# Mixer of a three-layer macaron kernel in a new order, with five dummy matmuls round the first turn of its second LayerNorm

**Profile.** How to read it: one execution, slowest core, us unless ns; L and a number is a source line. 1 busy time by engine, 2 the same in 40 slices (tenths; PEclk the granted TensorE clock), 3 DMA queues, 4 the chain that set the end, 5 groups by cost and what they waited for, 6 DMA issues and landing times. The chain is left out here.

```text
span 314.5 us, 6747 instructions; the slowest of 8 cores (312.2 to 314.5 us)
## 1 busy us (share of the span) xinstructions
PE 292.3 (93%) x2682; PEld 160.2 (51%) x2682; DVE 211.7 (67%) x493; ACT 207.4 (66%) x379; POOL 96.2 (31%) x145
## 2 busy tenths in 40 slices
PE   5899988889999999999998998889999998999995
PEld 3638744322323454677784755433233254577775
DVE  6696585798887054886665665499898225787564
ACT  2185125588888837999853222578888963999890
POOL 6126236898984012121222041401010001022111
PEclk9997999999999999999999999999999999999999
DMA  4218910000000000000000000000000000000001
GB/s 121 40 32 216 282 38 2 2 0 2 0 3 0 2 2 1 2 0 2 2 0 3 0 2 4 0 0 2 2 1 2 0 3 0 2 0 2 3 2 33
DMA packets 11666, 6.39 MB, mean 20 GB/s; under 512 B 3146, under 2 KB 10612, under 8 KB 11636
## 3 DMA queue, kind: packets, MB, share of 16 engines
q1 hardware_dynamic: 11636, 5.97, 7.5%
HBM read 5.70 MB, written 0.26 MB: 19 GB/s over the span
## 5 line engine op out<-in xcount | busy, mean ns | idle before, releaser
L1075 DVE TENSOR_REDUCE s_mx<-s_raw 128x2 f32<-128x1024 f32 x64 | 75.1, 1220 | 9.9 <-PE s_raw L1257 9.9
L1161 ACT ACTIVATE s_prob<-s_low 128x512 f32<-128x512 f32 x128 | 67.5, 604 | 5.3 <-PE s_low L1290 4.8
L1601 ACT ACTIVATE e_h_hi<-e_hid,m_b 128x512 bf16<-128x512 f32 x64 | 49.4, 772 | 7.3 <-PE e_hid L1629 6.3
L1505 DVE TENSOR_TENSOR e_h_lo<-e_h_full,e_h_hi 128x512 bf16<-128x512 f32 x50 | 34.1, 691 | 26.2 <-ACT e_h_full L1610 25.9
L1610 ACT ACTIVATE e_h_full<-e_hid,m_b 128x512 f32<-128x512 f32 x64 | 49.5, 773 | 0.0
L1644 PE MATMUL e_yps<-m_w_hi,e_h_hi 128*128 128x128 bf16 x232 | 41.6, 219 | 0.0
L1646 PE MATMUL e_yps<-m_w_hi,e_h_lo 128*128 128x128 bf16 x232 | 41.5, 219 | 0.0
L1645 PE MATMUL e_yps<-m_w_lo,e_h_hi 128*128 128x128 bf16 x232 | 41.5, 219 | 0.0
L1290 PE MATMUL s_low<-s_q,s_k 32*128 32x512 bf16 x128 | 38.2, 380 | 2.3 <-ACT s_q L1151 2.2
L1689 POOL TENSOR_TENSOR e_h_lo<-e_h_full,e_h_hi 128x512 bf16<-128x512 f32 x14 | 16.2, 1158 | 70.1 <-ACT e_h_full L1610 70.1
L1310 PE MATMUL s_av<-s_prob,m_v_wide 128*32 128x256 f32 x448 | 35.7, 390 | 0.2
(11 more groups left out here) (379 smaller groups left out, 539.0 us busy)
## 6 DMA issues: line engine op xcount, KB each, us to landing
w_raw<-in_L_ffn_W SPq DMA_DIRECT2D x16, 256.0 KB, 5.9
m_x<-in_L_attn_x SPq DMA_DIRECT2D x1, 256.0 KB, 2.9
mx_phases<-in_L_attn_pos_phases SPq DMA_DIRECT2D x1, 256.0 KB, 3.6
out_x<-m_x SPq DMA_DIRECT2D x1, 256.0 KB, 2.5
m_w_g<-in_L_attn_Wg SPq DMA_DIRECT2D x1, 128.0 KB, 3.1
mx_w_raw<-in_L_ffn_weight SPq DMA_DIRECT2D x1, 64.0 KB, 2.6
m_w_pv<-in_L_attn_Wpv SPq DMA_DIRECT2D x1, 64.0 KB, 3.3
m_w_mk<-in_L_attn_Wk SPq DMA_DIRECT2D x1, 64.0 KB, 3.0
```

What stands on the lines that cost most here:

```text
L1075: dve.tensor_reduce(mx[:, i, h:h + 2], raw[raw_turn(m) % 2][:, :, :], AX.X, ALU.max, negate=True)\
L1161: act.activation(prob[:, prob_slot(g, i) + first + place, :], low[low_turn(m, place) % 3][:, :], ACT.Exp)\
L1505: dve.tensor_tensor(h_lo[:, e % SETS, c, :], h_full[:, c, :], h_hi[:, e % SETS, c, :], ALU.subtract)\
L1601: act.activation(h_hi[:, e % SETS, c, :], hid[n % 4][:, :], ACT.Gelu_apprx_tanh, bias=m.b1[:, e, c:c + 1])
```

**Timings so far.**

| | before |
|---|---|
| device time, median of 3 runs | 317.01 us (316.76 to 317.3) |
| the profiled execution's own time | 316.42 us |
| its span, slowest core | 314.5 us (cores 312.2 to 314.5) |
| mean granted TensorE clock | 0.995 on all cores |
| busy PE, VectorE, ScalarE, GpSimd | 292.3, 211.7, 207.4, 96.2 us |
| mixer, from the start to the next stage's first instruction | 0 to 49.0 us |

**Task.**

```python
x = L0_attn_x
x = x + 0.5 * _L0_ffn_ref(_layernorm(x, axis=-1), ...)
x = x + _L0_attn_ref(_layernorm(x, axis=-1), ...)
x = x + 0.5 * _L0_ffn_ref(_layernorm(x, axis=-1), ...)
...
# _L0_attn_ref, the mixer
pos_values = x @ Wpv + bpv
pos_mem_cos = jnp.cumsum(pos_cos * pos_values, axis=1)
pos_mem_sin = jnp.cumsum(pos_sin * pos_values, axis=1)
pos_ret = (pos_cos * pos_mem_cos + pos_sin * pos_mem_sin) / sqrtD
key_ph = jnp.tanh(x @ Wk + bk) * jnp.pi
key_cos, key_sin = (jnp.cos(key_ph), jnp.sin(key_ph))
kv_values = x @ Wkv + bkv
gate_in = jnp.concatenate([x, x_shifted], axis=-1)
gh = jax.nn.gelu(gate_in @ Wg1 + bg1, approximate=False)
value_gates = jax.nn.sigmoid(gh @ Wg2 + bg2)
kv_mem_cos = jnp.cumsum(kc_s * kv_values * value_gates, axis=1)
kv_mem_sin = jnp.cumsum(ks_s * kv_values * value_gates, axis=1)
gate_cumsum = jnp.maximum(jnp.cumsum(value_gates, axis=1), 1.0)
kv_ret = (key_cos * kv_mem_cos + key_sin * kv_mem_sin) / (jnp.sqrt(gate_cumsum) * sqrtD)
bh = jax.nn.gelu(x @ Wb1 + bb1, approximate=False)
bw = jax.nn.softmax(bh @ Wb2 + bb2, axis=-1)
blended = bw[..., 0:1] * pos_ret + bw[..., 1:2] * kv_ret
...
return x + ln @ Wo + bo
```

**Change tried.** The position tables are made with tokens on the partitions, straight from the loaded phases, so that the phases are no longer turned, and the positions' cumulative sums are products of TensorE with the triangular matrix `causal` and with ones (sums over earlier tiles by GpSimd) in the place of two scans and a turned_sum. The angle's steps stand between the two halves of LayerNorm u, whose products for the gate and the keys start by pairs. ScalarE loads the Gelu table early, and a Silu call in a one-column tile comes ahead of the Sin and Tanh calls. The gate's weights go from VectorE to GpSimd. TensorE's list is reordered, with three dummy matmuls ahead of u's first turn and two behind it; the dummies ahead of bl are 3 and 3 where they were 5, 2 and 6. Declarations, loads and the remaining helpers are left out below.

```diff
+            def gate_weights():
+                pool.wait_ge(gate_loaded.sem, gate_loaded.at())
+                pool.wait_ge(ones_done.sem, ones_done.at())
+                pool.tensor_scalar(m.w_g2[:, :], m.ones[:, 0:P], wg2[:, 0:1], None, ALU.mult).then_inc(gate_w_done.sem, 1)
+                pool.tensor_scalar(m.half_bg2[:, :], bg2[:, :], 0.5, None, ALU.mult).then_inc(gate_w_done.sem, 1)
...
+            def tile_sums(n, sums, src):
+                pool.wait_ge(pos_in.sem, pos_in.at(n + 1))
+                pool.tensor_tensor(sums[:, 0, :], src[:, 0:D], src[:, D:2 * D], ALU.add).then_inc(pos_tiles.sem, 1)
+                pool.wait_ge(pos_tiles.sem, pos_tiles.at(2 * n + 1))
+                pool.tensor_tensor(sums[:, 1, :], sums[:, 0, :], src[:, 2 * D:3 * D], ALU.add).then_inc(pos_tiles.sem, 1)
+            def gate_root():
+                pool.wait_ge(gm_done.sem, gm_done.at())
                 pool.tensor_tensor(gp[:, :], gm[:, :], m.half_pow[:, :], ALU.pow).then_inc(gp_done.sem, 1)
-                pool.wait_ge(gp_done.sem, gp_done.at())
-                pool.tensor_tensor(w1g[:, :], w1[:, :], gp[:, :], ALU.mult).then_inc(w1g_done.sem, 1)
...
             inverse_root("u")
+            gate_weights()
+            clear_rows(pool, m, zeroed)
+            tile_sums(0, sin_sums, sin_in)
+            tile_sums(1, cos_sums, cos_in)
+            add_norm()
+            gate_root()
             pool.wait_ge(v_zero.sem, v_zero.at())
             pool.memset(m.v_wide[:, :, :, DH:DH + 1], 1.0).then_inc(v_one.sem, 1)
-            add_norm()
...
             select_rows(pool, m, zeroed, selected)
-            key_weight()
             inverse_root("bl")
...
-                dve.wait_ge(phases_ps.sem, phases_ps.at())
-                dve.tensor_scalar(magic_turns[:, :], phase_bank[:, :], float(1 / (2 * np.pi)), MAGIC,
+                dve.wait_ge(phase_loaded.sem, phase_loaded.at())
+                dve.tensor_scalar(magic_turns[:, :], phase_row, float(1 / (2 * np.pi)), MAGIC,
                                   ALU.mult, ALU.add).then_inc(angle_done.sem, 1)
...
+                dve.wait_ge(pv_ps.sem, pv_ps.at())
+                for n, (dst, table) in enumerate(((sin_in, m.pos_sin), (cos_in, m.pos_cos))):
+                    dve.wait_ge(tables.sem, tables.at(n + 1))
+                    dve.tensor_tensor(dst[:, :], pv_bank[:, :], table[:, :], ALU.mult).then_inc(pos_in.sem, 1)
+            def gated_values():
+                dve.wait_ge(gate_done.sem, gate_done.at())
+                dve.tensor_scalar(gate_plus[:, :], gate[:, :], 1.0, None, ALU.add).then_inc(gate_plus_done.sem, 1)
                 dve.wait_ge(mixer_loaded.sem, mixer_loaded.at())
-                dve.wait_ge(pv_ps.sem, pv_ps.at())
-                for n, (dst, table) in enumerate(((cos_in, m.pos_cos), (sin_in, m.pos_sin))):
-                    dve.wait_ge(tables.sem, tables.at() if n == 0 else tables.at(1))
-                    dve.scalar_tensor_tensor(out=dst[:, :], in0=pv_bank[:, :], scalar=m.b_pv[:, 0:1], in1=table[:, :],
-                                             op0=ALU.add, op1=ALU.mult).then_inc(pos_in.sem, 1)
+                dve.wait_ge(kv_ps.sem, kv_ps.at())
+                dve.wait_ge(gate_plus_done.sem, gate_plus_done.at())
+                dve.scalar_tensor_tensor(out=kvg[:, :], in0=value_bank[:, :], scalar=m.b_kv[:, 0:1], in1=gate_plus[:, :],
+                                         op0=ALU.add, op1=ALU.mult).then_inc(kvg_done.sem, 1)
+            def key_size():
+                dve.wait_ge(kt_done.sem, kt_done.at())
+                dve.scalar_tensor_tensor(out=kt_size[:, :], in0=kt[:, :], scalar=-1.0, in1=kt[:, :],
+                                         op0=ALU.mult, op1=ALU.max).then_inc(kabs_done.sem, 1)
+            def key_input(n):
+                dst, table = ((key_in_s, m.key_sin), (key_in_c, m.key_cos))[n]
+                dve.wait_ge(kvg_done.sem, kvg_done.at())
+                dve.wait_ge(key_done.sem, key_done.at(n + 1))
+                dve.tensor_tensor(dst[:, :], kvg[:, :], table[:, 0:S], ALU.mult).then_inc(key_in.sem, 1)
...
+            def position_product(n):
+                dst, table = ((pos_s, m.pos_sin), (pos_c, m.pos_cos))[n]
+                dve.wait_ge(pos_mem_ps.sem, pos_mem_ps.at(n + 1))
+                dve.tensor_tensor(dst[:, :], x_bank[n][:, :], table[:, :], ALU.mult).then_inc(pos_mul.sem, 1)
+            def position_sum():
+                dve.wait_ge(pos_mul.sem, pos_mul.at())
+                dve.tensor_tensor(pos_all[:, :, :].rearrange("p t d -> p (t d)"), pos_s[:, :], pos_c[:, :], ALU.add)\
+                    .then_inc(pos_all_done.sem, 1)
+            def key_weight():
+                dve.wait_ge(gp_done.sem, gp_done.at())
+                dve.wait_ge(scal_done.sem, scal_done.at())
+                dve.tensor_tensor(w1g[:, :], w1[:, :], gp[:, :], ALU.mult).then_inc(w1g_done.sem, 1)
...
             norm_apply("a", row_tile, z, (2, 3))
             ternary_sum()
             whole_turns()
-            norm_stats("u", x_tile, ffn_ps["a"])
-            norm_apply("u", x_tile, u, range(NT))
-            angle_parts()
-            gate_weights()
+            pair_stats("u", 0, x_tile, ffn_ps["a"])
+            angle_part(0)
+            norm_apply("u", x_tile, u, (0, 1))
+            pair_stats("u", 1, x_tile, ffn_ps["a"])
+            angle_part(1)
+            norm_apply("u", x_tile, u, (2, 3))
+            angle_part(2)
+            angle_bounds()
             dve.wait_ge(cols_ps.sem, cols_ps.at())
             dve.tensor_copy(m.max_rows[:, :], small_bank[:, 1:2]).then_inc(cols_done.sem, 1)
-            position_memory()
+            position_inputs()
             gated_values()
-            key_retrieval()
+            key_size()
+            key_input(0)
+            key_input(1)
+            gate_ones()
+            key_memory(0)
+            key_memory(1)
+            gate_bound()
+            key_products()
+            position_product(0)
+            position_product(1)
+            branch_weights()
+            position_sum()
+            key_weight()
             norm_stats("bl", u_tile, bl_done, blend)
             norm_apply("bl", u_tile, z, range(NT))
             linear_weights()
             act.wait_ge(w_loaded.sem, w_loaded.at())
             act.activation(w_abs[:, :], w_raw[:, :], ACT.Abs, accum_out=w_row[:, 0:1]).then_inc(abs_done.sem, 1)
+            act.wait_ge(constants.sem, constants.at())
+            act.activation(warm[:, 0:1], m.half_pi[:, :], ACT.Gelu)
             turned("a", turn_bank)
             turned("u", turn_bank)
-            act.wait_ge(constants.sem, constants.at())
-            act.activation(warm[:, 0:1], m.half_pi[:, :], ACT.Sin)
             for c, pair in enumerate(PAIRS):
                 act.wait_ge(z_done["u"].sem, z_done["u"].at(2 * c + 2))
                 act.activation(m.x[:, pair, :], tile3(x_bank[c][:, 0:HALF], 2), ACT.Copy).then_inc(x1_done.sem, 1)
+            act.wait_ge(mixer_loaded.sem, mixer_loaded.at())
+            act.wait_ge(gh_ps.sem, gh_ps.at())
+            act.activation(gh[:, :], w_bank[:, :], ACT.Gelu, bias=m.b_g1[:, 0:1]).then_inc(gh_done.sem, 1)
+            act.activation(warm[:, 1:2], m.half_pi[:, :], ACT.Silu)
             act.wait_ge(angle_done.sem, angle_done.at())
             act.activation(m.pos_sin[:, :], angle[:, 3, :], ACT.Sin).then_inc(tables.sem, 1)
             act.wait_ge(size_done.sem, size_done.at())
             act.activation(m.pos_cos[:, :], size[:, :], ACT.Sin, bias=m.half_pi[:, 0:1], scale=-1.0)\
                 .then_inc(tables.sem, 1)
-            act.activation(warm[:, 1:2], m.half_pi[:, :], ACT.Gelu)
-            act.wait_ge(mixer_loaded.sem, mixer_loaded.at())
-            act.wait_ge(gh_ps.sem, gh_ps.at())
-            act.activation(gh[:, :], w_bank[:, :], ACT.Gelu, bias=m.b_g1[:, 0:1]).then_inc(gh_done.sem, 1)
-            act.wait_ge(kt_ps.sem, kt_ps.at())
-            act.activation(kt[:, :], turn_bank[0][:, :], ACT.Tanh, bias=m.b_k[:, 0:1]).then_inc(kt_done.sem, 1)
-            act.wait_ge(bh_ps.sem, bh_ps.at())
-            act.activation(bh[:, :], x_bank[1][0:D // 2, :], ACT.Gelu, bias=m.b_b1[:, 0:1]).then_inc(bh_done.sem, 1)
             act.wait_ge(gate_w_done.sem, gate_w_done.at())
             act.wait_ge(gate_ps.sem, gate_ps.at())
             act.activation(gate[:, :], turn_bank[1][:, :], ACT.Tanh, bias=m.half_bg2[:, 0:1], scale=0.5)\
                 .then_inc(gate_done.sem, 1)
-            act.wait_ge(branch_ps.sem, branch_ps.at())
-            act.activation(gate_col[:, :], small_bank[:, 0:NT], ACT.Tanh, bias=m.half_bg2[:, 0:1], scale=0.5)\
-                .then_inc(gate_col_done.sem, 1)
-            act.activation(branch_col[:, :], small_bank[:, NT:2 * NT], ACT.Tanh, bias=m.half_bb2[:, 0:1], scale=0.5)\
-                .then_inc(branch_done.sem, 1)
+            act.wait_ge(kt_ps.sem, kt_ps.at())
```

(164 more changed lines are left out.)

68 lines of the change are left out of this document (34 added, 34 removed).

**Effect.** Change in run time: +0.99%.

The changed kernel takes 319.64 us (median of 5 runs, 318.17 to 321.72) against 316.76 us (316.42 to 317.3): the ratio is 1.0099, 95% interval 1.0077 to 1.0121. It is slower, where 314.0 us was forecast, and outside the range. Executions in which one die ran at a lower clock throughout, as one of 345.02 us of the kernel before, are left out of the ratios and of the means over executions.

A forecast was written before the change was run, and what follows sets the result against it. The mixer's chain of handovers between engines was taken to bound the kernel; the third LayerNorm's turn 2.4 us earlier plus 0.6 for the second following at once made 3.0 us less, 314.0 us, between 311.6 and 316.6.

The forecast's parts named there:

- the third LayerNorm's turn: End of the mixer's chain: starts at about 38.8 us instead of 41.23, 2.4 us earlier; blending alone would allow 37.
- some 11 us of TensorE's work behind the gate's column: From the gate's column at about 27.4 us to the third LayerNorm's turn at about 38.8, with TensorE as the chain.
- 4.4 us from the column to the keys' turned sum: TensorE behind the gate's column: gate sums 1.2 us, position product 1.5, branch 0.9, dummies 0.6, before the keys' sums.
- 4.9 us from the end of the keys' two sums: TensorE's two adds of rows (0.6 us each), biases, transposes and three dummies, 4.9 us in all before the turn.
- the fall of the clock: Strongest way to slower: clock at 0.50 over some 8 of 11 us, 4 us more, giving 318 us; slower overall 0.09.
- all ways to slower: The whole kernel: the chance that the change makes it slower, given as 0.09.
- The gate's Gelu: Early part of the mixer: the gate's Gelu starts at 19.9 us instead of 21.53, 1.6 us earlier.
- 1.02 us for each 512 columns: Rate at which TensorE gives the second LayerNorm's products from 16.10 us, used for the early part.
- The way from the gate's Gelu to the gate's column: Behind the Gelu: a table load of 1.28 us and seven ScalarE calls of 0.3 to 0.7, column at about 27.4.
- one table load: ScalarE behind the gate's Gelu, before the gate's column: one table load of 1.28 us.

**Why the prediction was wrong.**

**The main cause.** The new order makes TensorE the chain from the gate's column (VectorE's item gate_one) to the third LayerNorm's turn, and leaves it idle for about 2 us just ahead. Behind this wait the granted clock fell to 0.50 (a low stretch, in what follows) on all eight cores, for 3 to 10 us, and on six a second time for 7 us. Filling that wait with eight dummy matmuls, and nothing else, took the first stretch away on every core, left a second one on three cores where six had it, and brought the ratio to the kernel before from 1.0099 (1.0077 to 1.0121) to 1.0039 (1.0010 to 1.0068). Leaving out as well the five dummies round the first turn of the second LayerNorm brought it to 1.0012 (0.9987 to 1.0037), which is no loss that can be measured. That idleness itself is what the clock answers to is not shown: with the small products of the mixer's output moved into the wait TensorE was busy all through, and the first stretch stayed on six of eight cores.

**How much the clock took.** In the changed kernel's profiled execution, compared with cores at full clock, in the mean of the eight cores: 1.9 us between the gate's column and the keys' turned sum (6.4 against 4.5), 0.6 us in that sum (2.66 against 2.05), 1.5 us from the blend to the statistics of LayerNorm c (8.7 against 7.2), and 0.4 us far behind (3.2 on one core of eight). That is 4.4 us. The mean span rose by 2.7 us, from 313.3 to 316.0, so by this estimate the order without its low stretches would have been some 1.7 us faster than before. This execution was the longest of five; over all five the mean span rose by 1.5 us. The Trainium skill, page "TensorE: Matmul & The Clock Gate", section "What's actually happening", says that "the default state is throttled, and activity releases the throttle"; the trace agrees in the first microseconds (one 512-column product in 2.07 us on core 6, a later one in 1.02) and behind the idle wait of the changed kernel, while with small products in that wait TensorE was busy and the clock fell to 0.50 all the same on six cores.

**The step that failed.** The prediction counted some 11 us of TensorE's work behind the gate's column at full rate. It gave 4.4 us from the column to the keys' turned sum, which took 6.1 to 7.1 us on the eight cores (4.5 with the wait filled), and 4.9 us from the end of the keys' two sums, through the adds, to the third LayerNorm's turn; the blend starts where these sums end, and on the slowest core the turn came 5.7 us behind it. It kept the fall of the clock as its way to a slower kernel: 4 us more and 318 us, with all ways to slower at a chance of 0.09. That mechanism is the one that came, at about that cost (4.4 us in the mean of the profiled execution). What was misjudged is its chance: a term that belonged in the sum stood at nothing. On the slowest core the third LayerNorm's turn started at 46.2 us where 38.8 was forecast; of these 7.4 us, 4.0 lie behind the gate's column, 2.5 are the Gelu's later start and 0.9 the way from the Gelu to the column. The kernel before showed a stretch at 0.50 in the same part of the program on the core that was read, and its other seven cores show one each too, six of them behind the blend. In both orders every core had a low stretch in the mixer; a list in which TensorE's work is the chain pays for it wherever it falls.

**The Gelu.** The gate's Gelu was forecast at 19.9 us in place of 21.5. The mean came to 19.4, but the cores lay between 17.1 and 22.4, where before they lay between 20.6 and 22.1, so on the core that the metric takes it came no earlier (22.4 us, against 21.5 on the slowest core before). The reason is the moment at which TensorE's rate doubles. The forecast took its 1.02 us for each 512 columns from a 512-column product that passes its columns twice, in 2.05 us; that is the half rate, a product at full rate takes 1.02 us in all, and the moment of the change was no term of the sum. On core 0 of the changed kernel (timeline):

```profile
12.97 1.12 PE L874 MATMUL mx_bank<-m_b_pv_row,m_ones 1*128 1x512 f32 x2
14.02 0.70 PE L826 MATMUL mx_bank<-m_u_t,m_w_g 128*128 128x256 f32 x2
...
17.08 0.69 ACT L744 ACTIVATE mx_gh<-mx_bank,m_b_g 128x512 f32<-128x512 f32 x1 [0.74 <-PE mx_bank L828]
```

On core 6 the same two took 2.07 and 1.22 us, and the rate doubled only behind 22 us. The five dummies did not bring the change forward on every core: with them six cores ran at full rate by 16.5 us and two not before 20 us; without them the Gelu started within 1.0 us on all cores (19.4 to 20.4), and the kernel took 318.61 us. The Trainium skill, page "TensorE: Matmul & The Clock Gate", section "What's actually happening", says that the point of change depends on when a kernel's first matmul lands against the clock gate's own cycle, and varies by 500 ns to either side. The trace agrees that it varies, but by far more: it lay between 9 and 23 us on the eight cores of one execution.

**Gelu to the gate's column.** The way from the gate's Gelu to the gate's column on VectorE, taken as 7.5 us, was 8.4. One microsecond of it is GpSimd's sum x+u, which now falls beside VectorE's key products. In the changed kernel, timeline of core 7:

```profile
25.09 1.71 POOL L428 TENSOR_TENSOR mx_base<-m_x,mx_u 128x512 f32<-128x512 f32 x1
25.68 1.67 DVE L620 TENSOR_TENSOR mx_key_in_c<-mx_kvg,m_key_cos 128x512 f32<-128x512 f32 x1
```

With the sum moved ahead of GpSimd's tile sums, in the kernel with the output's adds moved too (core 2):

```profile
18.64 1.27 POOL L428 TENSOR_TENSOR mx_base<-m_x,mx_u 128x512 f32<-128x512 f32 x1
...
25.59 0.69 DVE L620 TENSOR_TENSOR mx_key_in_c<-mx_kvg,m_key_cos 128x512 f32<-128x512 f32 x1
```

The product takes 0.69 us in the place of 1.67, and the step 7.4 us in the place of 8.4. The Trainium skill, page "SBUF — State Buffer", section "SBUF: two separate sides", says that a VectorE operation with two SBUF inputs and a GpSimd operation that reads SBUF take a shared port pair in turn, each for a whole instruction; the trace agrees, as the product that took 1.67 us ended 0.55 us behind GpSimd's sum.

**What held.** At full clock the chain was sized well: gate column to turned sum 4.5 us (forecast 4.4), and the turn of the third LayerNorm 4.5 us behind the blend on core 7, held by TensorE's list and not by the blending, as forecast (at 4.9). With the wait filled, core 5 had no low stretch in the mixer and its Gelu at 19.5 us, and its span was 311.6 us where that of core 5, the slowest, had been 314.5: 2.8 us less, for a forecast of 3.0. In the changed kernel core 7, with a single low stretch of 3 us, had a span of 312.7 us, the same as before. There was one table load between the gate's Gelu and its column, also as forecast.

**What stays open.** Why the output's small products in the wait did not keep the clock up on six cores where eight dummies did on all, and what the second stretch needs to go, were not settled. Nine dummies ahead of the third LayerNorm's turn in the place of three shortened it to 3 us on four cores, and the kernel took 323.92 us. The 0.4% that stays with the wait filled is put down to the spread of the cores by their spans; no run takes the spread away by itself.

**What to carry to other kernels.**

When an edit makes TensorE the chain, read the granted clock by seconds on every core, and where the stretch ahead of that chain is idle or holds small products, price a low stretch behind it: here, behind a 2 us wait, it cost 1.6 to 2.6 us up to the keys' turned sum. Fill such a wait with dummies that end before it does, and look whether the clock held; real work in it may not do the same, and dummies that stand in the chain only delay. On eight cores count the slowest, not the mean: a change that moved the mean start of a step 2 us ahead and widened its spread gained nothing on the slowest core here.

**What the runs showed of the hardware beyond that.**

The profile gives a granted clock of 1.00 from the start, but matmuls ran at half rate until some moment between 9 and 23 us, so early durations and not that column tell the rate. The same four matmuls of the changed kernel, on core 0 and then on core 6:

```profile
10.20 0.71 PE L812 MATMUL mx_bank<-m_w_eff,m_u_t 128*128 128x128 f32 x4
10.89 1.22 PE L812 MATMUL mx_bank<-m_w_eff,m_u_t 128*128 128x128 f32 x4
```

A low stretch of 7 us can also come far behind the change. Core 5 of the changed kernel, in the view by stretch (the stretch, its length, busy us of PE, PEld, DVE, ACT and POOL, granted clock, DMA share, GB/s), has it

```profile
180.00:184.00 4.00, 4.00 (x15) 3.00 (x14) 0.78 (x2) 0.00 (x0) 0.00 (x0) 0.50 0.00 0
```

in code that the diff doesn't touch. From the next stage's first statistics to the end it took 268.4 us there and 265.2 on the other seven. Each core that had it lost the same 3.2 us: one of eight in the changed kernel and one with the wait filled, two with the output's adds moved, four with nine dummies ahead of the turn, four with the wait filled and the five dummies left out; none without the five dummies alone, and none in the kernel before or in it with fewer dummies. What decides which core gets it was not found.
